# Other states loaded without squared magnitudes, weight splits moved to GpSimd, and queue and instruction orders changed

**Profile.** How to read it: one execution, slowest core, us unless ns; L and a number is a source line. 1 busy time by engine, 2 the same in 40 slices (tenths; PEclk the granted TensorE clock), 3 DMA queues, 4 the chain that set the end, 5 groups by cost and what they waited for, 6 DMA issues and landing times. The chain is left out here.

```text
span 1575.9 us, 27926 instructions
## 1 busy us (share of the span) xinstructions
PE 1397.0 (89%) x10097; PEld 1289.3 (82%) x10097; DVE 1056.9 (67%) x1904; ACT 879.9 (56%) x1526; POOL 222.5 (14%) x131
## 2 busy tenths in 40 slices
PE   6899979989989998997499998998988884799887
PEld 5899869989989998997498997887887673687775
DVE  5600148888889889888342464676888755878963
ACT  3432357677767776674343455665776652655533
POOL 2500014222422242223000000000000000000000
PEclk9899999999999999998799999999999986899998
DMA  7233311132131224125456457869777846543201
GB/s 228 80 120 120 111 71 54 53 134 106 53 133 53 106 93 147 53 106 145 124 147 161 138 164 204 223 176 258 241 201 221 264 147 238 177 166 135 101 1 54
DMA packets 78467, 217.01 MB, mean 138 GB/s; under 512 B 7040, under 2 KB 13504, under 8 KB 74304
## 3 DMA queue, kind: packets, MB, share of 16 engines
q1 hardware_dynamic: 73280, 182.57, 33.4%
q0 software_dynamic: 5120, 33.56, 10.3%
HBM read 131.69 MB, written 84.41 MB: 137 GB/s over the span
## 5 line engine op out<-in xcount | busy, mean ns | idle before, releaser
L67 PE MATMUL bank<-T_then_woT_then_measT_hi,fold_then_intT_hi 128*128 x768 | 221.0, 288 | 9.3 <-DVE fold_then_intT_lo L966 5.8
L68 PE MATMUL bank<-T_then_woT_then_measT_lo,fold_then_intT_hi 128*128 x768 | 218.1, 284 | 0.0
L69 PE MATMUL bank<-T_then_woT_then_measT_hi,fold_then_intT_lo 128*128 x768 | 218.0, 284 | 0.0
L67 PE MATMUL bank<-q_then_out_parts,T_then_woT_then_measT_hi 128*128 128x256 f32 x512 | 153.3, 299 | 23.1 <-DMA q_then_out_parts<-attended 14.0
L67 PE MATMUL bank<-fold_then_intT_hi,attn_hi 128*128 128x512 f32 x384 | 154.2, 402 | 12.0 <-issue 10.1
L67 PEld LDWEIGHTS bank<-T_then_woT_then_measT_hi,fold_then_intT_hi 128*128 128x128 f32 x768 | 148.1, 193 | 13.5 <-issue 6.8
L68 PE MATMUL bank<-fold_then_intT_lo,attn_hi 128*128 128x512 f32 x384 | 152.9, 398 | 0.0
L69 PE MATMUL bank<-fold_then_intT_hi,attn_lo 128*128 128x512 f32 x384 | 152.5, 397 | 0.0
L68 PE MATMUL bank<-q_then_out_parts,T_then_woT_then_measT_hi 128*128 128x256 f32 x512 | 148.4, 290 | 0.0
L68 PEld LDWEIGHTS bank<-T_then_woT_then_measT_lo,fold_then_intT_hi 128*128 128x128 f32 x768 | 148.3, 193 | 0.0
L69 PE MATMUL bank<-q_then_out_parts,T_then_woT_then_measT_lo 128*128 128x256 f32 x512 | 148.3, 290 | 0.0
(11 more groups left out here) (252 smaller groups left out, 3711.8 us busy)
## 6 DMA issues: line engine op xcount, KB each, us to landing
attended<-oT_split SPq DMA_DIRECT2D x17, 2048.0 KB, 7.2
q_then_out_parts<-attended POOLq DMA_DIRECT2D x64, 512.0 KB, 9.4
carry<-states SPq DMA_DIRECT2D x34, 768.0 KB, 6.1
states<-z_out SPq DMA_DIRECT2D x32, 768.0 KB, 4.2
folded_weights<-fold_out SPq DMA_DIRECT2D x32, 384.0 KB, 2.3
carry<-folded_weights SPq DMA_DIRECT2D x32, 384.0 KB, 5.0
cosines_of_pairs<-cosines SPq DMA_DIRECT2D x34, 256.0 KB, 2.1
carry<-cosines_of_pairs SPq DMA_DIRECT2D x34, 256.0 KB, 3.3
```

What stands on the lines that cost most here:

```text
L67: nc.tensor.matmul(out, lh, rh, start=first, stop=False)
L68: nc.tensor.matmul(out, lh, rl, start=False, stop=False)
L69: return nc.tensor.matmul(out, ll, rh, start=False, stop=last)
```

**Old kernel.**

| what | value |
|---|---|
| median of 3 runs | 1575.69 us (1573.33 to 1577.3) |
| profiled execution, own time | 1577.77 us |
| its span in the profile | 1575.9 us |
| PE busy | 1397.0 us (89%) |
| DVE busy | 1056.9 us (67%) |
| ACT busy | 879.9 us (56%) |
| POOL busy | 222.5 us (14%) |
| queue of SyncE: packets, bytes, share of the 16 DMA engines | 73280, 182.57 MB, 33.4% |
| queue of GpSimd: the same | 5120, 33.56 MB, 10.3% |

**Task.**

```python
sr, si = enc(er...), enc(ei...)                 # LayerNorm, gelu, two linear layers
qr, qi, kr, ki, vr, vi = heads(s @ W.T + b)     # all six projections
ar = qr.kr + qi.ki;  ai = qi.kr - qr.ki         # 4 x 4 scores per token and head
w = softmax(sqrt(ar**2 + ai**2 + 1e-8) / 8)
attn_r, attn_i = (w @ vr) @ Wo_r.T + bo_r, (w @ vi) @ Wo_i.T + bo_i
R = attn_r @ int_Wr[n] - attn_i @ int_Wi[n]     # per state n
I = attn_r @ int_Wi[n] + attn_i @ int_Wr[n]
phase = arctan2(Ii*Rj - Ri*Ij, Ri*Rj + Ii*Ij)   # for every pair of states, per element
f = cos(phase) * strength[..., None]
sup_r, sup_i = sum_ij f*Rj, sum_ij f*Ij         # then divided by their common norm
amp = sqrt(mr**2 + mi**2)                       # mr, mi: complex product with meas_M
out = gelu(LayerNorm(amp @ post_W.T + post_b) * post_g + post_be)
```

**Change tried.**

1. Attend: the low parts of the next chunk's weights are computed by GpSimd, after each chunk's last step, and no longer by VectorE. The second load of attention rows leaves this stage; the first `int` rows wait for the first load of attention rows.
2. Interact: attention rows are loaded one step earlier in GpSimd's list (from s = 1), and `int` rows go to GpSimd's queue. The turns of the first `int` weights stand ahead of the second step's projection. The tail's turns, stores and loads are reordered.
3. Interact: of an earlier state only real and imaginary parts are loaded (two rows of three); ScalarE squares both, VectorE adds them, in one buffer `other_sq`.
4. Measure: the eight norm matmuls of a tile stand between those of the first product; VectorE's and ScalarE's lists are reordered.

```diff
@@ stage_attend
             sp.wait_ge(s_wtf, len(WJ))
+            sp.wait_ge(seam.s_oin, 16 * RI * HC)
...
+            def next_weights_lo(c):
+                pool.wait_ge(freed["dve"], done(j_o - 1, (c - 1) * NQ + NQ - 1, "dve"))
+                for i, (ri, n) in enumerate(VJ):
+                    pool.wait_ge(s_fhi, c * len(VJ) + i + 1)
+                    nc.gpsimd.tensor_tensor(fold[1][:, ri, n], fold_in[:, i % SLOTS], f32(fold[0][:, ri, n]),
+                                            ALU.subtract).then_inc(s_flo, 1)
...
-            pool.wait_ge(seam.s_af, len(WJ))
-            pool.wait_ge(s_out, 16 * (STEPS - NQ + 4))
-            seam.load_out(pool, o_dram, 1)
...
                     chunk_bias(c + 1)
-                    split_weights(c + 1, range(2))
...
-                if last:
-                    split_weights(c + 1, range(2, SLOTS))
...
-                    if last and j % 4 == 2:
-                        split_weights(c + 1, range(SLOTS + j // 2 - 1, SLOTS + j // 2 + 1))
@@ stage_interact
-        other = carry.buf[:, 0:2 * STATES * D].rearrange("p (s r d) -> p s r d", s=2, r=STATES)
+        other = carry.buf[:, 0:2 * RI * D].rearrange("p (s r d) -> p s r d", s=2, r=RI)
+        other_sq = carry.buf[:, 2 * RI * D:3 * RI * D].rearrange("p (r d) -> p r d", r=RI)
...
-                sp.dma_start(other[:, j % 2], z_dram[i, rows_of(s, k)]).then_inc(s_other[j % 2], 16)
+                sp.dma_start(other[:, j % 2], z_dram[i, rows_of(s, k), 0:RI]).then_inc(s_other[j % 2], 16)
...
-            pool.wait_ge(seam.s_stored, 16 * (NQ * KD + 2))
-            for s in range(2, STEPS):
+            def load_rows(n):
+                if n > 1:
+                    pool.wait_ge(s_tf, turn_0(n))
+                for ri, src in enumerate((int_r, int_i)):
+                    pool.dma_start(rows[:, ri], src[n].rearrange("(m p) d -> p m d", p=P)).then_inc(s_rows, 16)
+
+            for s in range(1, STEPS):
                 pool.wait_ge(s_af, n_a * s)
+                pool.wait_ge(seam.s_stored, 16 * min(NQ * (KD - 1) + s + 3, NQ * KD + 2))
                 seam.load_out(pool, o_dram, s)
+                if s % NQ == 2 and s // NQ < N - 1:
+                    load_rows(s // NQ + 1)
...
-                pe.wait_ge(s_oin, 16 * RI * HC * (s + 1))
                 if s == 1:
                     pe.wait_ge(s_ahi0, n_a)
+                    for t in range(n_t):
+                        turn_int(n, t)
+                pe.wait_ge(s_oin, 16 * RI * HC * (s + 1))
...
+            def other_squares(s, k, b):
+                if b < len(others(s, k)):
+                    j = first_job(s, k) + b
+                    act.wait_ge(s_other[j % 2], 16 * (j // 2 + 1))
+
+                    at_least(act, s_p, j)
+                    nc.scalar.activation(other_sq[:, 0], other[:, j % 2, 0], ACT.Square)
+                    nc.scalar.activation(other_sq[:, 1], other[:, j % 2, 1], ACT.Square).then_inc(s_osq, 1)
...
                     if j < 2 and 1 <= s < STEPS:
                         attn_hi(s - 1, j + 1)
+                    if j in (2, 5) and 2 <= s:
+                        other_squares(s - 2, 1, j // 4)
...
                     squares(s - 1, 0)
+                    other_squares(s - 1, 0, 0)
...
                     k1(s - 1, 1)
+                    other_squares(s - 1, 0, 1)
...
-                dve.wait_ge(s_other[j % 2], 16 * (j // 2 + 1))
+                dve.wait_ge(s_osq, j + 1)
+                nc.vector.tensor_tensor(other_sq[:, 0], other_sq[:, 0], other_sq[:, 1], ALU.add).then_inc(s_om, 1)
                 dve.wait_ge(s_m, TT * s + k + 1)
+                dve.wait_ge(s_om, j + 1)
...
-                nc.vector.tensor_tensor(prod[:, b], z[:, k, 2], other[:, j % 2, 2], ALU.mult).then_inc(s_p, 1)
+                nc.vector.tensor_tensor(prod[:, b], z[:, k, 2], other_sq[:, 0], ALU.mult).then_inc(s_p, 1)
...
+            state(s - 1, 0)
             meas_lo((6, 7))
             first_gains()
-            state(s - 1, 0)
@@ stage_measure, VectorE's list for tile t
                 if t:
                     ampT_lo(t - 1)
-                if 0 < t < TILES - 2:
+                if t + 1 < TILES:
+                    weight(t + 1)
+                if t + 2 < TILES:
                     products(t + 2)
-                if 0 < t < TILES - 1:
-                    weight(t + 1)
                 if t:
                     layer(t - 1)
-                if t + 2 < TILES:
-                    cosines(t + 2)
-                    gains(t + 2)
-                if t > 1:
+                if t == TILES - 1:
                     layernorm(t - 2)
                 norm(t)
+                if t + 2 < TILES and NLATE[t + 2] < 2:
+                    cosines(t + 2)
                 amp_sum(t)
+                if t + 2 < TILES:
+                    if NLATE[t + 2] > 1:
+                        cosines(t + 2)
+                    gains(t + 2)
+                if 1 < t < TILES - 1:
+                    layernorm(t - 2)
```

More of the change, by code:

```diff
@@ L693, in _, with step @@
                 nc.gpsimd.memset(f32(v[:]), 0.0)
-            with pool.Fori(0, KD) as c:
-                with pool.Fori(0, NQ) as q:
[L696 to L702, removed]
+            def step(it):
+                expand(it)
+                pool.wait_ge(freed["dve"], done(j_k + N - 1, it, "dve"))
+                for s in range(2):
+                    nc.gpsimd.tensor_tensor(k_[s][:, :, NKI_, :], const.zero[:].unsqueeze(2).to_broadcast([P, G, P]),
+                                            f32(k_[s][:, :, KI_, :]), ALU.subtract).then_inc(s_nki, 1)
+            def next_weights_lo(c):
[4 more added lines that the diff above has]
+                                            ALU.subtract).then_inc(s_flo, 1)
+            with pool.Fori(0, KD - 1) as c:
+                with pool.Fori(0, NQ) as q:
+                    step(c * NQ + q)
+                next_weights_lo(c + 1)
+            with pool.Fori(0, NQ) as q:
+                step((KD - 1) * NQ + q)
             pool.wait_ge(freed["dve"], done(n_j - 1, STEPS - 1, "dve"))
@@ L1096, in stage_interact @@
         s_dif, s_sum = sem("int_differences"), sem("int_sums")
+        s_rows = sem("int_rows_in")
+        rows_in = lambda n: (s_rows, 32 * n) if n else (s_int, 32)
         s_tf, s_thi, s_tlo = sem("turn_filled"), sem("turn_hi"), sem("turn_lo")
@@ L1106, in stage_interact @@
         s_cst = [sem(f"cosines_stored_{b}") for b in range(2)]
-        s_tiny = sem("tiny_ready")
+        s_tiny, s_osq, s_om = sem("tiny_ready"), sem("other_squares"), sem("other_mag2")
         STEPS = N * NQ
@@ L1152, in _ @@
         def _(sp):
-            def load_rows(n):
-                sp.dma_start(rows[:, 0], int_r[n].rearrange("(m p) d -> p m d", p=P)).then_inc(s_int, 16)
-                sp.dma_start(rows[:, 1], int_i[n].rearrange("(m p) d -> p m d", p=P)).then_inc(s_int, 16)
             def load_other(j):
@@ L1202, in first_tile_cosines, with post_rows @@
                         sp.dma_start(shared.cos[:, p], cos_dram[p, 0:P]).then_inc(shared.s_cosin, 16)
+            def post_rows():
                 sp.wait_ge(s_tf, turn_0(N) + len(MJ))
@@ L1212, in _ @@
                     store_z(s - 2, 1)
[L1213 to L1216, removed]
                 if 1 <= s <= STEPS:
@@ L1224, in _ @@
                     first_tile_rest()
+                if s == STEPS:
+                    first_tile_cosines()
                 if 2 <= s:
@@ L1227, in _ @@
                 if s == STEPS:
-                    first_tile_cosines()
+                    post_rows()
                 if 1 <= s <= STEPS:
@@ L1257, in turn_int @@
                 if j == 0:
-                    pe.wait_ge(s_int, 32 * (n + 1))
+                    pe.wait_ge(*rows_in(n))
                     at_least(pe, s_m, TT * NQ * n - 1)
@@ L1269, in attn @@
                 n, q = step_of(s)
-                pe.wait_ge(s_oin, 16 * RI * HC * (s + 1))
                 if s == 1:
                     pe.wait_ge(s_ahi0, n_a)
+                    for t in range(n_t):
+                        turn_int(n, t)
+                pe.wait_ge(s_oin, 16 * RI * HC * (s + 1))
                 for j, (ri, m) in enumerate(AJ):
-                    if q == 1:
+                    if q == 1 and n:
                         for t in BESIDE[j]:
@@ L1289, in turn_meas, with product @@
                 mm.then_inc(s_tf, 1)
-            def product(s, beside=()):
+            def product(s, beside={}):
                 n, q = step_of(s)
@@ L1299, in product @@
                     for nth, i in enumerate(Z_ORDER):
+                        g = 3 * t + nth
                         if s == STEPS - 1:
@@ L1306, in product @@
                         mm.then_inc(s_zf, 1)
-                        for j in beside[3 * t + nth:3 * t + nth + 1]:
-                            turn_meas(j)
+                        if g in beside:
+                            turn_meas(beside[g])
             for s in range(1, STEPS):
                 attn(s)
```

(53 more changed lines are left out.)

**Forecast.** Three consecutive loops: TensorE paces attend, TensorE and VectorE share interact and measure. The terms 8 + 2 + 7 + 5 - 5 + 10 = 27 us off 1575.7 gave about 1549 us, range 1525 to 1574.

**Outcome.** Slower: a run takes 0.97% more time than it did.

| what | before | after |
|---|---|---|
| median, 4 runs each | 1576.49 us | 1590.37 us (1588.44 to 1593.37) |
| ratio, 95% interval | | 1.0097 (1.0077 to 1.0117) |
| profiled execution, own time, and its span | 1577.77, 1575.9 us | 1588.97, 1587.2 us |
| PE, DVE, ACT, POOL busy | 1397.0, 1056.9, 879.9, 222.5 us | 1389.3, 1066.2, 913.4, 271.1 us |

The kernel became slower by about 14 us, where 27 us faster was forecast, and the time lies outside the range. The span splits at two instructions that both kernels have: the first turn of the `Wo` rows at the end of attend, and the first turn of the `post_W` rows at the start of measure.

What follows compares the result with a forecast made beforehand.

Steps and rivals of the forecast that it cites:

- Moving the weight splits to GpSimd: Attend: 24 splits leave VectorE, where four stand ahead of output sums at chunk ends; 8 us gained.
- moving the second load out of the stage: Attend: dropping the second load of attention rows from the stage's end; 2 us gained.
- smaller loads and a queue order that no longer holds the attention rows back: Interact: a third fewer other-state bytes and the queue order return about half of TensorE's 14.0 us wait, 7 us.
- the reordered last step: Interact: reordering the last step was counted as another 5 us gained.
- The end of interact at about 1275 us: Where the prediction put the border between the second loop, interact, and the third, measure.
- the price of the recomputed squares: Interact: squares add 42 us on ScalarE, sums 23 us on VectorE; 5 us charged for nearly full VectorE.
- the way to the other side: Interact: squares between evictions wait, TensorE's banks run dry; 32 us lost, about 1581 us; slower overall had chance 0.10.
- the second step that failed: Measure: VectorE's sum ahead of cosines and gains shortens TensorE's 19.1 us wait for the root; 10 us gained.

**Why the prediction was wrong.**

The change was forecast to take 27 us off and made the kernel slower by 14 us (1590.4 for 1576.5). Two losses outweigh the gains. The squares of earlier states, recomputed and no longer loaded, cost 26.8 us in interact, and the new lists and the spread norm matmuls cost 21.2 us in measure; attend and the rest of interact gained 37 us (all by the profiled spans, whose difference is 11 us). Both losses were undone alone and together: with squared magnitudes loaded again the kernel took 1562.6 us, with cosines and gains ahead of the amplitudes' sum again 1571.3, with both 1541.9.

**Attend: right, and more than forecast.** Moving the weight splits to GpSimd was counted as 8 us and moving the second load out of the stage as 2; the stage ends 14.9 us earlier, though the same split takes 1.85 us on GpSimd and 0.95 on VectorE. In the stage's loop TensorE's wait for VectorE's output sums fell from 17.6 to 9.6 us (in the part that the prediction looked at, from 12.4 to 7.2). What the forecast left out is TensorE's busy time: the same 4673 matmuls were busy 5.7 us less, at a granted clock of 1.00 for 0.99. The two moves were not undone one by one. The Trainium skill's page "GPSIMD Engine Reference", section "4.1 Engine selection", puts element-wise work of two inputs on GpSimd at about twice VectorE's time; the trace agrees (1.95 times).

**Interact: the moves of queues and instructions gained more than forecast, and mostly elsewhere.** With the magnitudes loaded again, interact takes 574.3 us, 21.8 less than before; 7 us had been forecast from smaller loads and a queue order that no longer holds the attention rows back, and 5 from the reordered last step. Of TensorE's 14.0 us of waits for these rows the new queue order alone took back 2.3 (11.7 with three rows of a state loaded), and with two rows 9.1 (4.9 left). The 21.8 us are 15.8 less idle time of TensorE and 6.0 less busy time for the same matmuls; of its waits, that for ScalarE's evictions of the attention projection (the copies that free TensorE's banks) fell most, from 8.6 to 1.3. Which of the moves earned them was not tried. The end of interact at about 1275 us was read too early, too: measure starts at 1323.2.

**Interact: the price of the recomputed squares is the first step that failed.** The prediction had their busy time right (42 us on ScalarE and 23 on VectorE; 42.4 and 23.4 measured) and charged 5 us for it, on the ground of VectorE's 68.46 busy of 80 us; ScalarE's 42 us got no charge in the sum. They cost 26.8 us of 601.1. A mean busy share says nothing about where in the step an engine is free: with squares, TensorE stood 20.1 us for ScalarE's evictions, without them 1.3, and with the idle time the granted clock was 0.92 and not 0.94, the same matmuls 9.7 us longer. The prediction did name these evictions as the way to the other side, with 32 us lost, but there the squares wait for a load and for VectorE's previous product. That mechanism does not hold as given. In the changed kernel ScalarE's squares show no wait for a load, and 16.9 us for VectorE's product; and with the magnitudes loaded and the same squares and sums still made, their results used by nobody, so that the two engines don't wait for each other for them, the kernel took 1590.7 us all the same. That its 32 us lie near the 26.8 is in part luck. With the squares for the second half of each step moved behind the evictions it took 1610.0. What is shown is that the work at this place suffices for the loss. Whether an earlier place would do, and what ScalarE's and VectorE's shares are, stays open.

**Measure: the sign is the second step that failed, and the larger one, by 31 us.** Making the amplitudes' sum ahead of cosines and gains was counted as 10 us gained, since TensorE waited 19.1 us for the root behind that sum. That wait did fall, to 6.6 us. But the sum needs the end of TensorE's product, so VectorE now stands before the norm and the sum (60.3 us in the stage, 18.2 before) with 5 to 13 us of its own work still behind them in six of the eight tiles. Its wait for ScalarE's squares ahead of the low parts of the weighted sum fell in exchange (25.7 to 5.9 us), and its busy time is the same (180.0 and 180.2 us), but the next tile's low parts come late: TensorE's wait for them rose from 2.5 to 41.8 us, and the stage takes 21.2 us more. The prediction let VectorE's 37.32 busy of 40 us only cut the gain to 10 us. It did not ask what a wait put ahead of a nearly full engine's own work would hold up.

With cosines and gains alone put ahead of the sum again, the stage takes 254.5 us for 252.7 before. The spread norm matmuls, to which the prediction gave no price, have a part in the loss: between the matmuls of a tile's two products they lengthen these by 1.8 us, while in one group they fall into time in which TensorE waits anyway. With them in one group again and the new lists kept, the kernel took 1574.7 us and measure 260.3; with all of the old lists and the spread norm 1574.8 and 259.1. So each half costs 6 to 8 us alone, both together 21. That the lengthened products are the link, and not the norm that comes later to VectorE, is argued and not shown; and with cosines and gains put back the spread norm costs hardly anything.

**What to carry to other kernels.**

Before an operation is moved ahead in an in-order list because someone waits for it, ask what it waits for itself, and what stands behind it: an engine near its limit should do its independent work while the input is being made. A load replaced by recomputation is paid on the engines at the place in the step where the work falls (interact took 601 us with the squares at one place and 623 with half of them later); price it by what stands behind it in their lists, not by the engines' free share of time. A bundle of changes that loses may hold a larger gain: here two pieces taken back turned 14 us slower into 34 us faster.

**What the runs showed of the hardware.**

Sixteen matmul records of one column (eight products, two each), put between others of 512 columns at granted clock 1.00, lengthened the stream of 48 by 1.8 us (13.0 for 11.2), 0.22 us for each of the eight. The records of a pair last 0.28 us and overlap their neighbours; after each pair the next matmul took 0.47 instead of 0.40 us. They are not free in a stream that is full. Within one stage the granted clock was lower in the kernel with more idle time on TensorE: in interact 0.92 for 0.94, where 17.1 us more of idle time came with 9.7 us more of busy time for the same 2978 matmuls; in the loop of attend 0.99 for 1.00, with 8.3 us more idle and 5.7 us more busy.
